# A decoder layer on eight cores: the experts' second layer in plain float32

**Profile.** One profiled execution on the slowest core, in us unless ns is written; L12 is line 12 of the kernel. 1 busy time (PEld: TensorE's weight loads), 2 busy tenths in 40 slices (PEclk: granted clock), 3 DMA queues, 4 the chain that ended last, 5 costly groups with the idle time before them and its releaser, 6 DMA issues.

```text
span 501.7 us, 8489 instructions; the slowest of 8 cores (491.1 to 501.7 us)
## 1 busy us (share of the span) xinstructions
PE 412.1 (82%) x2770; PEld 331.8 (66%) x2770; DVE 338.4 (67%) x848; ACT 224.5 (45%) x576; POOL 166.4 (33%) x276
## 2 busy tenths in 40 slices
PE   5389989888698999999899899984754799899900
PEld 3256757656686789766887679752743688789900
DVE  0978898976576745887197956889957546443344
ACT  5304244434258932873258623878432233333203
POOL 5300202010305411445025431545742445545212
PEclk9769999988799999999899999998778889999965
DMA  6742352433120001101010010599110112412052
GB/s 184 194 112 104 74 177 67 142 79 127 31 69 2 0 3 45 43 24 38 27 38 7 1 44 2 152 301 303 44 36 22 58 62 66 154 59 66 12 167 84
DMA packets 36485, 40.37 MB, mean 80 GB/s; under 512 B 4979, under 2 KB 31862, under 8 KB 36441
## 3 DMA queue, kind: packets, MB, share of 16 engines
q1 hardware_dynamic: 33468, 32.46, 22.1%
q0 software_dynamic: 2976, 7.38, 4.5%
HBM read 25.60 MB, written 11.47 MB: 74 GB/s over the span
## 4 chain that ended last, share of the span: by engine, by line
PE 48%; DVE 15%; DMA 5%; POOL 4%; ACT 4%; issue 4%; SPq 0%; POOLq 0%; DVEq 0%; ACTq 0%
PE c_ring L61 6%; PE c_ring L62 5%; PE c_ring L63 5%; PE c_score L1180 4%; PE c_ring L1215 3%; PE c_ring L1203 3%; DVE c_top L1441 2%; PE e_yps L63 2%; DMA e_xb<-dispatched_rows,o_block_rows 2%; PE e_yps L61 2%; PE e_yps L62 2%; POOL e_xb L1895 2%; PE e_hps L63 2%; PE e_hps L61 2%; PE e_hps L62 2%
## 5 line engine op out<-in xcount | busy, mean ns | idle before, releaser
L1101 POOL TENSOR_SCALAR c_E<-c_E,c_recip 128x256 f32<-128x256 f32 x128 | 59.0, 479 | 76.1 <-DVE c_recip L1447 76.1
L1366 ACT ACTIVATE c_E<-c_score,c_bias 128x256 f32<-128x256 f32 x128 | 59.0, 483 | 0.0
L1203 PE MATMUL c_ring<-s_ident,c_E 128*128 128x128 f32 x256 | 36.0, 280 | 7.5 <-POOL c_E L1101 5.9
L1441 DVE TENSOR_REDUCE c_top<-c_score 128x4 f32<-128x1024 f32 x32 | 39.0, 1220 | 3.3 <-PE c_score L1180 3.1
L1203 PEld LDWEIGHTS c_ring<-s_ident,c_E 128*128 128x128 f32 x256 | 27.9, 142 | 16.9 <-POOL c_E L1101 11.7
L1215 PE MATMUL c_ring<-c_PT,c_V 128*64 128x256 f32 x256 | 34.9, 398 | 4.1 <-issue 3.5
L2012 POOL DMA_INDIRECT expert_shares<-e_y_sb,e_xb x23 | 24.5, 1067 | 40.6 <-DVE e_y_sb L2210 35.0
L2202 DVE TENSOR_TENSOR e_hT_lo<-e_tps,e_hT_hi 128x512 fp32r<-128x512 f32 x23 | 15.9, 691 | 31.1 <-ACT e_hT_hi L2157 29.3
L462 PE MATMUL g_grp<-g_level_x,g_level_k 128*128 128x256 f32 x128 | 30.0, 382 | 2.3 <-issue 1.4
L1895 POOL DMA_INDIRECT e_xb<-dispatched_rows,o_block_rows x23 | 27.3, 1185 | 10.8 <-issue 6.1
L462 PEld LDWEIGHTS g_grp<-g_level_x,g_level_k 128*128 128x128 f32 x128 | 23.9, 190 | 9.4 <-issue 5.0
(11 more groups left out here) (270 smaller groups left out, 1275.2 us busy)
## 6 DMA issues: line engine op xcount, KB each, us to landing
e_w_raw<-in_L_ffn_w_dram SPq DMA_DIRECT2D x16, 512.0 KB, 11.7
dispatched_rows<-s_unfilled SPq DMA_DIRECT2D x1, 3036.0 KB, 15.9
c_wkv_raw<-in_L_xattn_w_kv_dram SPq DMA_DIRECT2D x4, 512.0 KB, 5.6
e_share<-expert_shares SPq DMA_DIRECT2D x8, 256.0 KB, 4.8
g_level_x<-g_level_q SPq DMA_DIRECT2D x16, 96.0 KB, 2.3
g_x_in<-in_x_dram SPq DMA_DIRECT2D x4, 256.0 KB, 7.2
g_base_x<-g_base_f SPq DMA_DIRECT2D x16, 64.0 KB, 2.1
g_level_x<-g_level_q SPq DMA_DIRECT2D x16, 64.0 KB, 2.1
```

Of the source, the lines that this page charges most:

```text
L1101: ins = nc.gpsimd.tensor_scalar(e, e, recip[:, p % 4, j, tt:tt + 1], 1.0, ALU.mult, ALU.mult)
L1203: mm = nc.tensor.transpose(to[:, m * P:m * P + P], E[:, p % 4, j, tt, st * P:st * P + P], ident[:])
L1366: ins = nc.scalar.activation(E[:, p % 4, j, tt, :], score[:, 2 * (p % 2) + j, tt, :], ACT.Exp, bias=bias[:, p % 4, j, tt:tt + 1], scale=SCALE,
L1441: dve.tensor_reduce(top[:, p % 4], score[:, 2 * (p % 2):2 * (p % 2) + 2], AX.X, ALU.max).then_inc(top_made, 1)
```

**Old kernel.**

- median time: 499.81 us
- profiled execution's own time: 503.47 us
- its span, slowest core: 501.7 us, mean granted clock 0.921
- spans of the eight cores: 491.1 to 501.7 us
- TensorE busy: 412.1 us, 82%
- VectorE busy: 338.4 us, 67%
- ScalarE busy: 224.5 us, 45%
- GpSimd busy: 166.4 us, 33%
- 340 to 360 us: TensorE, VectorE busy: 11.68, 19.55 of 20.00 us, clock 0.74
- 380 to 390 us: TensorE, VectorE busy: 5.00, 7.01 of 10.00 us, clock 0.73
- 450 to 460 us: TensorE, VectorE busy: 10.00, 4.18 of 10.00 us, clock 1.00
- first bias product of the first layer, last of the second (starts): 369.4, 474.8 us

**Computes.**

```python
def _L0_ffn_ref(x, gate_w, gate_b, w1, b1, w2, b2):
    B, T, C = (4, 512, 256)
    E, H, K = (8, 512, 2)
    b, t, c = x.shape
    xf = x.reshape(b * t, c)
    logits = xf @ gate_w + gate_b
    probs = jax.nn.softmax(logits, axis=-1)
    gates, expert_idx = jax.lax.top_k(probs, K)
    h = jax.nn.relu(jnp.einsum('nc,ech->neh', xf, w1) + b1)
    expert_out = jnp.einsum('neh,ehc->nec', h, w2) + b2
    onehot = jax.nn.one_hot(expert_idx, E, dtype=xf.dtype)
    weights = jnp.einsum('nk,nke->ne', gates, onehot)
    out = jnp.einsum('ne,nec->nc', weights, expert_out)
    return out.reshape(b, t, c)
x = _layernorm(x + _L0_attn_ref(x, ...), axis=-1)
x = _layernorm(x + _L0_xattn_ref(x, ctx_1024, ...), axis=-1)
x = _layernorm(x + _L0_ffn_ref(x, ...), axis=-1)
```

**Change tried.** The second layer's weights stay as they are loaded, over keys and values; their rounded copy, the eight roundings and the eight subtractions fall away. The transposed hidden layer is copied out of PSUM once, by VectorE, where ScalarE rounded it and VectorE made the rest. Each of the four products of a block's second layer is one plain float32 product in place of three rounded ones. The bias rows and the results take the place of the rounded copy, so they are cleared and loaded after the heads' last outputs and not after the projection. The first layer's eight roundings and subtractions are spread anew. The first layer's arithmetic is as before.

```diff
@@ -1013,7 +1013,6 @@
         last_element = {"bank": None}
         heads_done = last_element["heads_done"] = (unit_ready, number(B - 1, f"o{PAIRS - 1}") + 1)
         last_element["banks_free"] = drained_at(B - 1, "z")
-        last_element["heads_projected"] = (unit_ready, number(B - 1, "h") + 1)
 
         def unit_bank(n, unit):
             return last_element["bank"] if n == B else ring[:, bank_of(n, unit)]
@@ -1059,7 +1058,7 @@
             sp.wait_ge(unit_ready, number(B - 1, "v3") + 1)
             sp.wait_ge(router.bias_stored, 16 * 2 * router.PARTS)
             experts.load(sp)
-            sp.wait_ge(*last_element["heads_projected"])
+            sp.wait_ge(*heads_done)
             experts.load_biases(sp)
             store(B - 1)
             sp.wait_ge(x_stored, 16 * B + 1)
@@ -1108,7 +1107,7 @@
                     pool.wait_ge(router.ordered, 1)
                     for b in range(router.EARLY):
                         experts.gather(b)
-                    pool.wait_ge(*last_element["heads_projected"])
+                    pool.wait_ge(*heads_done)
                     experts.clear_biases()
                 for n in range(2):
                     pool.wait_ge(var_made, i * 2 + n + 2)
@@ -1374,7 +1373,7 @@
 
 
 
-            ROUNDED_AT = {PAIRS - 3: range(0, 3), PAIRS - 2: range(3, 6), PAIRS - 1: range(6, 8)}
+            ROUNDED_AT = {PAIRS - 3: range(0, 2), PAIRS - 2: range(2, 4), PAIRS - 1: range(4, 5)}
 
             def step(n):
                 last = n == B - 1
@@ -1403,10 +1402,8 @@
                 for unit in end_units(n):
                     copy_unit(n, unit)
                     if last and unit == f"o{PAIRS - 1}":
-                        for e in range(8, 13):
+                        for e in range(5, 8):
                             experts.round_piece(act, e)
-                    if last and unit == "h":
-                        experts.round_piece(act, 13)
 
             for unit in INPUTS:
                 copy_unit(None, unit)
@@ -1681,9 +1678,6 @@
                             route_weights(n - 1)
                         elif p == 6:
                             order_early(n - 1)
-                        elif last and p == 7:
-                            for e in range(0, 4):
-                                experts.rest_piece(ve, e)
                 for unit in end_units(n):
                     if unit == "z":
                         centre(n)
@@ -1694,7 +1688,7 @@
                     if unit == "q1":
                         add_residual(n)
                     if last and unit == f"o{PAIRS - 1}":
-                        for e in range(4, 12):
+                        for e in range(0, 7):
                             experts.rest_piece(ve, e)
                     if last and unit == "h":
                         route_weights(n - 1)
@@ -1848,27 +1842,26 @@
         NE, D, HID = w1.shape
         KT, HT = D // P, HID // P
 
-        hi = Region(nc, "e_", shared.start, shared.start + OVER_HEADS)
         raw = Region(nc, "e_", shared.late, shared.end)
         self.W1 = Split(Region(nc, "e_", shared.middle, shared.outputs_at), raw, "w1", [P, NE, KT, HID], from_raw=True)
-        self.W2 = Split(hi, raw, "w2", [P, NE, HT, D], from_raw=True)
-        self.pieces = [(w1[e].rearrange("(k p) h -> p k h", p=P), self.W1, e) for e in range(NE)]
-        self.pieces += [(w2[e].rearrange("(k p) c -> p k c", p=P), self.W2, e) for e in range(NE)]
+        self.W2 = raw.tensor("w2", [P, NE, HT, D])
+        self.pieces = [(w1[e].rearrange("(k p) h -> p k h", p=P), self.W1.raw[:, e]) for e in range(NE)]
+        self.pieces += [(w2[e].rearrange("(k p) c -> p k c", p=P), self.W2[:, e]) for e in range(NE)]
 
         self.together = 4
         self.loaded = [sems.enter_context(nc.semaphore(f"e_w_loaded{n}")) for n in range(len(self.pieces) // self.together)]
         self.w_hi = sems.enter_context(nc.semaphore("e_w_hi"))
-        self.layer_lo = [sems.enter_context(nc.semaphore(f"e_w{n + 1}_lo")) for n in range(2)]
+        self.w1_lo = sems.enter_context(nc.semaphore("e_w1_lo"))
 
         over_outputs = Region(nc, "e_", shared.start + OVER_HEADS, shared.start + 2 * OVER_HEADS)
         self.xbT = Split(over_outputs, over_outputs, "xbT", [P, 2, KT, P])
         self.h_f = over_outputs.tensor("h_f", [P, 2, HID])
-        self.hT = Split(over_outputs, over_outputs, "hT", [P, 2, HT, P])
-
-        over_w1 = Region(nc, "e_", shared.outputs_at, shared.late)
-        self.b1_rows = over_w1.tensor("b1_rows", [P, NE, HID], BF16)
-        self.b2_rows = over_w1.tensor("b2_rows", [P, NE, D], BF16)
-        self.y_sb = over_w1.tensor("y_sb", [P, self.YB, D])
+        self.hT = over_outputs.tensor("hT", [P, 2, HT, P])
+
+        over_heads = Region(nc, "e_", shared.start, shared.start + OVER_HEADS)
+        self.b1_rows = over_heads.tensor("b1_rows", [P, NE, HID], BF16)
+        self.b2_rows = over_heads.tensor("b2_rows", [P, NE, D], BF16)
+        self.y_sb = over_heads.tensor("y_sb", [P, self.YB, D])
 
         self.low = Region(nc, "e_", shared.start + LOW_OF_CROSS, shared.kept)
         self.xb = self.low.tensor("xb", [P, self.XB, D + PLACE_WORDS])
@@ -1898,19 +1891,16 @@
                                           oob_is_err=False).then_inc(self.xb_loaded[position % self.XB], 16)
 
     def load(self, sp):
-        for n, (src, split, e) in enumerate(self.pieces):
-            sp.dma_start(split.raw[:, e], src).then_inc(self.loaded[n // self.together], 16)
-
-    def round_piece(self, act, n):
-        _, split, e = self.pieces[n]
-        act.wait_ge(self.loaded[n // self.together], 16 * self.together)
-        self.nc.scalar.activation(split.hi[:, e], split.raw[:, e], ACT.Copy).then_inc(self.w_hi, 1)
-
-    def rest_piece(self, ve, n):
-        _, split, e = self.pieces[n]
-        ve.wait_ge(self.w_hi, n + 1)
-        self.nc.vector.tensor_tensor(split.lo[:, e], split.raw[:, e], split.hi[:, e].bitcast(F32),
-                                     ALU.subtract).then_inc(self.layer_lo[n // self.NE], 1)
+        for n, (src, to) in enumerate(self.pieces):
+            sp.dma_start(to, src).then_inc(self.loaded[n // self.together], 16)
+
+    def round_piece(self, act, e):
+        act.wait_ge(self.loaded[e // self.together], 16 * self.together)
+        self.nc.scalar.activation(self.W1.hi[:, e], self.W1.raw[:, e], ACT.Copy).then_inc(self.w_hi, 1)
+
+    def rest_piece(self, ve, e):
+        ve.wait_ge(self.w_hi, e + 1)
+        self.nc.vector.tensor_tensor(self.W1.lo[:, e], self.W1.raw[:, e], self.W1.hi[:, e].bitcast(F32), ALU.subtract).then_inc(self.w1_lo, 1)
 
 
 def experts_pass(nc, block, sems, shared, weights, router, last_element, x, out, w_shape):
@@ -1973,7 +1963,7 @@
         res_loaded = sem("res_loaded")
         xb_loaded, bias_loaded = weights.xb_loaded, weights.bias_loaded
         x_ps = sem("x_ps"); x_hi = sem("x_hi"); x_lo = sem("x_lo")
-        h_ps = sem("h_ps"); h_made = sem("h_made"); t_ps = sem("t_ps"); hT_hi = sem("hT_hi"); hT_lo = sem("hT_lo")
+        h_ps = sem("h_ps"); h_made = sem("h_made"); t_ps = sem("t_ps"); hT_made = sem("hT_made")
         y_ps = sem("y_ps"); y_made = sem("y_made"); y_stored = [sem(f"y_stored{n}") for n in range(YB)]
         share_loaded = [sem(f"share_loaded{g}") for g in range(GROUPS)]
         sums = sem("sums"); scales_made = sem("scales_made"); tail_chain = sem("tail_chain"); var_made = sem("var_made"); rstd_made = sem("rstd_made")
@@ -2067,7 +2057,7 @@
 
                     pe.wait_ge(*last_element["banks_free"])
                     pe.wait_ge(bias_loaded, 32)
-                    pe.wait_ge(weights.layer_lo[0], NE)
+                    pe.wait_ge(weights.w1_lo, NE)
                 to = hps[:, b % 2, :]
                 nc.tensor.matmul(to, ones_rows[:], b1_rows[:, bass.ds(e, 1), :].rearrange("p a n -> p (a n)"), start=True, stop=False,
                                  skip_group_check=True)
@@ -2079,24 +2069,24 @@
             def hidden_transposed(b):
                 pe.wait_ge(h_made, b + 1)
                 if b >= 2:
-                    pe.wait_ge(hT_lo, b - 1)
+                    pe.wait_ge(hT_made, b - 1)
                 for k in range(HT):
                     mm = nc.tensor.transpose(tps[:, b % 2, k * P:k * P + P], h_f[:, b % 2, k * P:k * P + P], ident[:])
                 mm.then_inc(t_ps, 1)
 
             def results(b, e):
 
-                pe.wait_ge(hT_lo, b + 1)
+                pe.wait_ge(hT_made, b + 1)
                 if b >= 2:
                     pe.wait_ge(y_made, b - 1)
                 if b == 0:
-                    pe.wait_ge(weights.layer_lo[1], NE)
+                    for n in range(2, 4):
+                        pe.wait_ge(weights.loaded[n], 16 * weights.together)
                 to = yps[:, b % 2, 0:D]
                 nc.tensor.matmul(to, ones_rows[:], b2_rows[:, bass.ds(e, 1), :].rearrange("p a n -> p (a n)"), start=True, stop=False,
                                  skip_group_check=True)
```

(31 more changed lines are left out.)

**After the run.** Run time went down by 0.56%.

The changed kernel takes 497.59 us (median of 8 runs) where the kernel before takes 499.77; the ratio is 0.9944 [0.9923, 0.9965], so it is faster by 0.6%, with an interval that leaves out no change and lies below 1%. The forecast was 485.

The account below looks back on a forecast made before the run. The prediction took TensorE to bound the block loop and summed 12.5 (loop) + 3 (subtractions) + 2 (early gathers) - 3 (later waits) = 14.5 us off 499.8, so 485 us, 479 to 491 in 8 cases of 10.

Parts of the forecast that it names:

- the price of a plain product: Second layer in the block loop: four plain products take 0.87 us against 1.43, saving 0.56 us a block, 12.5 over 22.
- The rest of the sum: Outside the loop's products: 3 us from subtractions and 2 us from early gathers gained, 3 us returned at later gathers.
- What bounds the loop: Loop over 23 blocks of rows: TensorE bounds it, every chain step between 438 and 448 us being a TensorE step.
- The strongest rival: Block loop: gathers and scatters set the pace once TensorE is quicker; 500 us, not faster; within 2% had chance 0.13.
- The gain ahead of the loop: Before the first block's second layer: 3 us from three subtractions in the chain, plus 2 us from two early gathers.
- The term for the gathers: Early blocks' gathers: with five subtractions fewer before them, two may take 1.00 us instead of 2.00, saving 2 us.
- The return at the gathers: In the loop: a faster TensorE sooner reaches the wait on a late gather (6.37 us to land), giving back 3 us.
- The hidden layer's copy: Moves to VectorE, replaces a subtraction of the same size and is off the path; no time counted.

**Why the prediction was wrong.**

**The main cause.** The change moved the time by 2.2 us because two things nearly cancel. Ahead of the expert loop, work that fell away brought the first block's result 7.2 us sooner (382.7 to 375.5 us). In the loop the second layer became slower, not faster: 1.73 us a block against 1.43, a pace of 4.09 us against 3.79, some 6.6 us over 22 blocks. Each half was measured by itself. With the plain products alone, and every rounding and subtraction kept, the kernel took 505.4 us where the kernel before took 500.5 (ratio 1.0096). With the work ahead of the loop removed and three rounded passes in each block, it took 495.1 us (ratio 0.986).

**The step that failed: the price of a plain product.** The prediction read a line of the chain, "x8, 1.73 us", as eight plain products of 128 x 256, so 0.22 us each, 0.87 for four, and 12.5 us saved in the loop (22 times its 0.56 us is 12.3). That line is four products: a plain float32 product leaves two records on TensorE. The changed page shows 184 records for the 92 products that the program issues, and four products take 1.73 us, 0.43 each. A rounded product takes 0.119 us at the same clock (1.43 us for twelve), so a plain one costs 3.6 rounded ones and takes the place of three. The program in front of the reader would have shown it: the line that those eight records belong to, in cross attention's last projection, runs over two row tiles and two halves of the contraction, four products.

```python
                for tt in range(TT):
                    for kt in range(KT):
                        mm = multiply(nc, to[:, tt * D:tt * D + D], hT[:, kt, tt * P:tt * P + P], w2[:, kt, :],
                                      kt == 0, kt == KT - 1)
```

The Trainium skill, page "FP8 and Floating Point Precision", section "TensorE Precision Notes", says that a true FP32 product is 4 passes through the array; the traces agree to within a tenth, with 0.43 us against 4 x 0.119 = 0.48. By that rule the loop would have been forecast to lose.

**That this price was what moved the forecast** was tried by issuing two of the four products, so that the layer took the 0.87 us that the prediction had given it. The block then took 3.25 us and the time was 487.0 us (482.3 by the ratio of 0.965), about the 485 that were forecast. The rest of the sum did not hold term by term there: the first result came 6.3 us sooner than before (376.4), where 5 were counted ahead of the loop.

**What bounds the loop: right.** TensorE bounds it, before (3.79 us a block), after (4.09) and with half the products (3.25), each time with TensorE busy 10.00 of 10.00 us in a stretch of the loop. The strongest rival, that gathers and scatters on GpSimd would hold the pace and the time would stay at 500 us, did not come true at any of the three; that the measured 497.6 us lie nearer to its figure than to the forecast has another cause, the products.

**The gain ahead of the loop: right in kind, too small.** The prediction counted 3 us for three subtractions on the way to the first block's second layer, and 2 us for two early gathers that no longer run beside VectorE's subtractions; 7.2 us came. It saw that this layer waited for the last two subtractions (TensorE stood 5.0 us before it). What it left out is the layer itself, 3.05 us there (0.21 us a rounded product, the lower clock), behind which VectorE's first read of results and its table of the remaining blocks stood; without the subtractions it runs while VectorE is still routing. From the last element's slots to the first result it was 5.57 us before and 0.85 after (core 5). With four subtractions put back that nothing waits for it was 3.11, and the time rose by 2.6 us to 500.3. So 2.3 us are VectorE's time and 2.4 to 2.5 the wait of the layer. The slots themselves are 3.1 us sooner (the medians of the cores do not add up exactly); what that comes from was not divided further.

The term for the gathers was too large. A gather takes 1.9 to 2.0 us beside the subtractions and 1.00 after them, as said, but the five early gathers together take 7.6 us where they took 8.5 (mean of cores 2 to 7), so 0.9 us and not 2, and on core 7 nothing (8.15 against 8.22). With the four subtractions put back they also take 7.6. Whether the 0.9 us reach the first result is not shown.

**The return at the gathers: right for a faster loop, reversed here.** The prediction gave back 3 us because a faster TensorE reaches late gathers sooner. With the layer at 0.87 us, waits beyond the pace grew from 2.0 to 4.7 us. In the changed kernel the pace is slower, and they shrank to 0.8. With the plain products alone they were 0.3, which fits its loss of 4.9 us where the pace alone makes 6.6.

**The hidden layer's copy: right.** It takes 689 ns on VectorE, as the subtraction did (691), and TensorE does not wait for it in the loop.

**What to carry to other kernels.**

Price an operation by the number of times that the program issues it, not by the count of records beside a duration. Divide the group's count by the loop's trip count first: one plain float32 product here is two records and 0.43 us at full clock, against 0.119 for a rounded pass. Three rounded passes are then cheaper on TensorE (0.36 us) than one plain product, and what plain float32 can save is the splitting work on other engines, which pays only where that work is on the path. When a weight split is spread over queues, look for what stands behind its last pieces: here the first block's second layer and a routing table waited behind two subtractions of 2.3 us together.

**What the runs showed of the hardware.**

With half the products, a gather of 7.20 us let TensorE stand for 3.4 us between 415 and 425 us. Its granted clock was 0.67 of full speed from 420 to 425 us and 0.64 from 425 to 430 (the products ran at the lower of its two levels, 1.2 GHz, 0.43 us where they take 0.23 at 2.4 GHz), and 1.00 from 430 to 450. There the late gather cost more than its wait. The same stands in the kernel with three rounded passes and no work ahead of the loop: on core 5 TensorE stood for 3.3 us between 415 and 425 us, and the clock was 0.72, then 0.59, up to 430. In the kernel before, the 5.0 us ahead of the first block's second layer (core 5) were followed by rounded products of 0.21 us, where they take 0.12 later. Not every stand did it: on core 4 of the same kernel TensorE stood for 2.4 us between 425 and 430 us and its clock stayed at 1.00.

The two records are those of a plain float32 product with 256 columns: 184 for 92 products. The hidden layer's float32 transposes of 128 columns leave one each: 92 records in the changed kernel, for four in each of 23 blocks.
